# Regrouping the queries of a sequence pair in an early-fusion attention kernel on one core

## The chip, the core and the metric

One NeuronCore of one Trainium2 chip runs the whole kernel as one program. The metric is the device time of that program in microseconds (us); lower is better. TensorE (PE) multiplies and transposes, VectorE (DVE), ScalarE (ACT) and GpSimd (POOL) work beside it, and SyncE (SP) issues most of the DMAs. `PEld` in the profile is TensorE's weight load, which overlaps its matmuls.

## The reference, cut to what matters

```python
h = tok(x)                              # 16 sequences x 64 image tokens, width 256
h = concatenate([h, txt], axis=1)       # + 128 text tokens: 192 tokens a sequence
# attention on layernorm(h), 16 heads of 16 columns
w = floor(24 + (120 - 24) * scale)      # scale is a sigmoid, computed from the input
half = w // 2                           # at most 60
scores = einsum(q, k) / 4
band = abs(idx[:, None] - idx[None, :]) <= half
attn = softmax(where(band, scores, -1e30))
out = attn @ v, then per head @ W_o, then @ Wfc + bfc
h = h + out
# then a router with 8 experts, top 1, on layernorm(h): gelu(x @ W1 + b1) @ W2 + b2
h = h + gate * expert(layernorm(h))
```

The band matters here. Token 0 to 63 of a sequence is image, 64 to 127 the first half of its text (called ta below), 128 to 191 the second half (tb). No query looks further than 60 tokens, so an image query needs keys only of the image and ta, a tb query only keys of ta and tb, and a ta query can need all 192.

## The kernel before, in words

**Pairs and tiles.** The attention part goes over 8 pairs of sequences (`NP`). A pair has 384 tokens, held as three tiles of 128 rows: T0 is the 128 text tokens of the first sequence, T1 those of the second, TI the 64 image tokens of both. The tile decides how many keys a query row is given: rows of T0 and T1 get 192 keys, rows of TI get 128 (image and ta of their own sequence). The program says 384 and 256 for these, because two heads (an even and an odd one) lie side by side in a PSUM row.

**Steps.** A pair has six steps `j`, two for each tile (`t, m = divmod(j, 2)`; m is a half of the heads: 8 of 16). Each step has three parts on TensorE. `scores(k)` (L729) writes the band mask into four PSUM banks `S[g]` by 16 small matmuls of 32x32 with an identity (L741), and adds q times k to it: for T0 and T1 four calls with 128 query columns and 384 moving columns (L749), for TI 16 calls with 64 query columns and 128 moving columns (L758, L761). `values(k - 2)` (L783) multiplies the turned probabilities with v: for T0, T1 eight calls with 128 columns (L796) and eight with 64 (L800), for TI 16 calls with 64 (L806). `turns(k - 1)` (L766) transposes the probabilities: twelve 128x128 transposes into four PSUM tiles for 192 keys (L773), eight into two tiles for 128 keys (L778). `halves(k)` (L107) says 4 or 2. An fp32 matmul call is two instructions in the profile, a transpose or a bf16 matmul one.

**The other engines in a step.** DVE takes the row maximum of each `S[g]` (L1171, four a step), ACT the exponentials (L966, eight a step), which go to `prob`. `scores(k)` waits for all exponentials of step k - 1 (`exped`), as the banks are the same. The transposed probabilities are copied from PSUM to `probT` in as many copies as there are PSUM tiles: the first by ACT (L973, L975), the others by DVE (L1178, L1180). ACT copies the result of `values` (L983).

**Fills.** Between these parts stand the pair's other matmuls, in an order written out by hand: `FILLS` (L71) gives for step j and place A, B or C the fills and the pair they belong to (shift -1, 0, +1 or +2). IMG is the patch embedding (L649), drained by DVE at L1129; XT transposes the normalised tokens; Q, K (L663) and V (L668) are the projections, K drained by DVE at L1140 and L1145, V at L1162 and L1164; TT turns the attention output (L690), ONT turns it again (L694), FC is the output projection (L701), whose residual and statistics DVE does (L1202 to L1207); RK is the router's ranking (L707 to L712). `FIRST` (L82) is what is done ahead of step 0 and `LAST` (L86) what follows the last step. Every fill, every `values` result and every turned tile takes the next of four PSUM banks (`RING`, L89), and waits until the one four places earlier is drained; in `LAST` the ring has two banks.

**Once a pair, on DVE.** `route` (L1215) at the end of step 5, `ln1` (L1082; the statistics of the next pair's tokens, L1091, L1094) and `place_tokens` (L1235) at the end of step 0, all ahead of the maxima of the step that follows. POOL normalises the next pair's tokens after `ln1` (L1466), adds a bias to them (L1471, which increments `hb_ready`), and normalises the attention result (L1480).

**DMA.** SP's queue loads the text of pair P + 2 (`load_text`, L505 to L511; two DMAs), moves halves of v to the partitions on which they are needed (`place_text_v`, `place_image_v`; six a pair), and writes the rows of a pair (`rows_to_dram`; four a pair). Each waits in SP's queue in program order.

**After the attention.** The expert part handles 31 tiles of 128 tokens (L864, L879), from about 320 us to the end. Its first tiles are woven into `LAST`.

```python
def halves(k):
    return 4 if k % 6 < 4 else 2
```

## Time and profile before

| | |
|---|---|
| median of 3 runs | 567.9 us (566.61 to 569.32) |
| the profiled execution | 568.92 us, of which 566.8 us are the span of the trace |
| TensorE busy (matmul, weight load) | 530.2 us (94%), 444.4 us (78%) |
| DVE, ACT, POOL busy | 304.0 us (54%), 261.3 us (46%), 211.5 us (37%) |
| TensorE in the chain that ended last | 75%; DVE 13%, ACT 5% |
| the text of a pair, issue to landing (median) | 5.6 us |
| DMA | 71.99 MB, 127 GB/s mean |

The time of an execution is a little more than its span. Busy times are sums over the span and share no bound: an engine can be busy for long and still not be what the end waits for. The kernel has two parts with different limits, the attention (to about 320 us) and the experts, so the shares have to be read by stretches of time. The granted clock of TensorE is 1.00 of 2.4 GHz in most slices of the page.

### The profile page before, as it was taken

The page shows a single profiled execution, that of the slowest core. Times are in us where ns is not written, and L with a number is a line of the kernel's source. Part 1 is how long each engine was busy: PE and PEld are TensorE (multiplying, and loading weights), DVE is VectorE, ACT ScalarE, POOL GpSimd, SP SyncE. Part 2 cuts the span into 40 slices and gives each one's busy share as a digit, 9 for nine tenths or more (in the row PEclk, how much of TensorE's full clock was granted, in tenths as well). Part 3 has the DMA queues.
Part 4 walks back from the last instruction along what each step waited for, and adds up shares of the span by engine and source line. Part 5 has one row for each costly group of instructions (what it writes and reads, how often), then busy time and mean ns, then how long its engine had stood idle before and what let it go on. Part 6 is the DMA issues. An engine that isn't in the chain of part 4 may idle for free.

```text
span 566.8 us, 16453 instructions
## 1 busy us (share of the span) xinstructions
PE 530.2 (94%) x6071; PEld 444.4 (78%) x6072; DVE 304.0 (54%) x907; ACT 261.3 (46%) x842; POOL 211.5 (37%) x299
## 2 busy tenths in 40 slices
PE   6989999999999999998999899999999999999992
PEld 3767778678677676785867698889999999999981
DVE  4666787977978878879888636211111111111110
ACT  1356575564755755646656744243222333223330
POOL 5640254452642734616444236422222222222211
PEclk8989999999999999999999999999999999999997
DMA  7381311323123113331157321785555556555100
GB/s 252 112 324 43 108 45 28 103 43 96 53 45 110 41 29 104 44 110 40 26 172 254 140 94 39 248 319 188 197 197 204 202 197 204 197 193 205 60 12 0
DMA packets 28048, 71.99 MB, mean 127 GB/s; under 512 B 9599, under 2 KB 15744, under 8 KB 22738
## 3 DMA queue, kind: packets, MB, share of 16 engines
q1 hardware_dynamic: 22274, 58.24, 31.4%
q0 software_dynamic: 4736, 11.31, 6.6%
q10 hardware_dynamic: 976, 1.58, 0.9%
q8 instruction: 42, 0.69, 0.5%
q14 instruction: 20, 0.16, 0.1%
HBM read 59.22 MB, written 10.59 MB: 123 GB/s over the span
## 4 chain that ended last, share of the span: by engine, by line
PE 75%; DVE 13%; ACT 5%; issue 2%; DMA 1%; POOL 1%; SPq 0%; DVEq 0%; POOLq 0%
PE bank L864 19%; PE bank L879 19%; PE bank L663 6%; PE bank L773 5%; PE bank L649 4%; PE bank L668 3%; ACT prob L966 3%; PE bank L749 3%; DVE nmax L1171 3%; PE bank L796 3%; PE bank L701 3%; PE bank L741 2%; DMA w_sb<-in_patches 1%; PE bank L778 1%; PE bank L800 1%
## 5 line engine op out<-in xcount | busy, mean ns | idle before, releaser
L966 ACT ACTIVATE prob<-bank,nmax 128x192 f32<-128x192 f32 (+1 forms) x384 | 130.2, 429 | 85.1 <-DVE nmax L1171 85.1
L1040 ACT ACTIVATE hidT<-bank,w_sb 128x128 f32<-128x128 f32 x248 | 70.7, 368 | 150.1 <-PE bank L864 146.2
L864 PEld LDWEIGHTS bank<-tokT,w_sb 128*128 128x128 f32 x992 | 115.6, 192 | 3.7 <-issue 2.2
L864 PE MATMUL bank<-tokT,w_sb 128*128 128x128 f32 x992 | 116.3, 275 | 1.8 <-DVE probT L1180 1.1
L879 PE MATMUL bank<-w_sb,hidT 128*128 x496 | 112.8, 380 | 2.8 <-DVE y_sb L1406 2.8
L879 PEld LDWEIGHTS bank<-w_sb,hidT 128*128 128x128 f32 x496 | 91.7, 190 | 14.8 <-issue 3.7
L1171 DVE TENSOR_REDUCE nmax<-bank 128x2 f32<-128x384 f32 (+1 forms) x192 | 84.8, 504 | 20.9 <-PE bank L749 17.1
L1567 POOL DMA_INDIRECT out<-y_sb,tmeta x31 | 31.1, 1004 | 140.5 <-DVE y_sb L1406 137.3
L773 PE MATMUL bank<-cst,prob 128*128 128x128 f32 x384 | 57.8, 283 | 4.1 <-ACT probT L973 3.1
L1313 DVE COPY tokT<-bank 128x256 f32<-128x256 f32 x29 | 12.3, 424 | 87.0 <-PE bank L829 86.9
L773 PEld LDWEIGHTS bank<-cst,prob 128*128 128x128 f32 x384 | 42.4, 141 | 16.2 <-ACT probT L973 5.7
L663 PE MATMUL bank<-xT,wqkv_sb 128*128 128x128 f32 x384 | 52.2, 280 | 2.3 <-ACT xT L996 1.2
L663 PEld LDWEIGHTS bank<-xT,wqkv_sb 128*128 128x128 f32 x384 | 46.3, 191 | 5.6 <-issue 1.6
L1178 DVE COPY probT<-bank 128x384 f32<-128x384 f32 x96 | 49.5, 544 | 1.9 <-PE bank L773 1.8
L1406 DVE SCALAR_TENSOR_TENSOR y_sb<-bank,tmeta,y_sb 128x256 f32<-128x256 f32 x31 | 15.0, 484 | 62.7 <-PE bank L879 62.6
L1475 POOL TENSOR_SCALAR rstd<-mv 128x1 f32<-128x1 f32 x24 | 5.8, 242 | 111.9 <-DVE mv L1207 111.9
L1512 POOL DMA_INDIRECT rows_sb<-rows_scratch,tmeta x31 | 30.5, 982 | 18.4 <-issue 8.5
L1480 POOL TENSOR_SCALAR hx<-hx,mv,rstd 128x256 f32<-128x256 f32 x24 | 29.7, 1239 | 1.7
L1466 POOL TENSOR_SCALAR xhat<-h,mv,rstd 128x256 f32<-128x256 f32 x24 | 30.0, 1259 | 1.1 <-POOL std L1462 0.2
L649 PE MATMUL bank<-w_sb 128*128 128x256 f32 x96 | 24.8, 413 | 4.2 <-DMA w_sb<-in_patches 4.2
L1505 POOL DMA_INDIRECT slot_table<-meta,slot_i x24 | 24.4, 1016 | 6.6 <-issue 6.1
L668 PE MATMUL bank<-wqkv_sb,xT 128*128 128x264 f32 x96 | 25.4, 387 | 0.0
(200 smaller groups left out, 704.7 us busy)
## 6 DMA issues: line engine op xcount, KB each, us to landing
w_sb<-in_w SPq DMA_DIRECT2D x31, 1028.0 KB, 4.6
w_sb<-in_w SPq DMA_DIRECT2D x8, 1024.0 KB, 5.0
rows_scratch<-hx SPq DMA_DIRECT2D x16, 256.0 KB, 2.3
w_sb<-in_patches SPq DMA_DIRECT2D x1, 2304.0 KB, 8.1
h<-in_txt SPq DMA_DIRECT2D x16, 128.0 KB, 5.6
rows_scratch<-hx SPq DMA_DIRECT2D x16, 128.0 KB, 2.4
b_bc<-in_b SPq DMA_DIRECT2D x1, 1024.0 KB, 10.4
w_sb<-in_w_tok ACTq DMA_DIRECT2D x2, 384.0 KB, 4.6
```

The source lines that it names most:

```text
L649: last = mm(ps[:, 0:D], patch_sb[:, P, k, :], wtok_sb[:, k, :], start=(k == 0), stop=(k == KD - 1))
L663: last = mm(dst, wqkv_sb[:, k, c + 128 * m:c + 128 * m + 128], xT[:, k, 128 * t:128 * t + 128], start=(k == 0), stop=(k == 1))
L668: last = mm(ps[:, 0:DE], xT[:, k, 128 * t:128 * t + 128], wqkv_sb[:, k, 2 * D:3 * D + E], start=(k == 0), stop=(k == 1))
L773: last = nc.tensor.transpose(ps[:, 128 * c:128 * c + 128], prob[:, k % 2, g, 128 * c:128 * c + 128], eye)
L864: last = mm(up_ps[r][n][:, 128 * (f % 4):128 * (f % 4) + 128], w1_sb[:, c, k * FF + 128 * f:k * FF + 128 * f + 128], tokT[:, r, k, :], sta ...
L879: last = mm(dst, hidT[:, r, k, :], w2_sb[:, bass.ds(e, 1), k, :].rearrange("p a n -> p (a n)"), start=(k == 0), stop=(k == FT - 1))
L966: last = a_(prob[:, k % 2, g, c], S[g][:, c], ACT.Exp, bias=nmax[:, g, i:i + 1])
L1040: last = a_(hidT[:, r, f, :], up_ps[r][n][:, 128 * (f % 4):128 * (f % 4) + 128], ACT.Gelu, bias=w1_sb[:, c, 2 * FF + f:2 * FF + f + 1])
L1171: v.tensor_reduce(nmax[:, g, :], S[g][:, 0:2 * n].rearrange("p (a n) -> p a n", a=2), AXX, ALU.max, negate=True).then_inc(maxed, 1)
L1178: last = v.tensor_copy(probT[:, g, :], bank_of(key)[:, 0:384])
L1512: q.indirect_dma_start(rows_sb[:, t, :], None, rows_dram[0:EARLY_BATCHES * SEQ, :] if early else rows_dram, bass.IndirectOffsetOnAxis(ap=t ...
L1567: q.indirect_dma_start(out, bass.IndirectOffsetOnAxis(ap=tmeta[:, u, 0:1], axis=0), y_sb[:, r, :], None, bounds_check=TOK - 1, oob_is_err= ...
```

## The change

The three tiles of a pair are cut differently. X0 is image and tb of the first sequence, X1 tb and image of the second, TA the ta half of both. Rows of X0 and X1 get 128 keys, rows of TA get 192. `halves` is turned round, so a pair has four steps with 128 keys and two with 192. All q-times-k calls now have 64 query columns: eight a step, with 256 or 384 moving columns. All `values` calls have 64 columns: 16 a step for X0, X1 and 32 for TA. As tiles now consist of two half tiles of different origin, the image rows and V of X0 and X1 are drained by two DVE instructions of 64 partitions, the text of a pair is loaded by four DMAs and the rows of a pair are written by six. The text load waits for `hb_ready` 3P instead of 3P - 1 (of that pair's number P). The mask has 896 columns instead of 640, in three pieces, and `FIRST` and `LAST` change. In `FILLS` only the names change: X0, X1 and TA stand where T0, T1 and TI stood.

```diff
-T0, T1, TI = 0, 1, 2
+X0, X1, TA = 0, 1, 2
...
-FIRST = [("IMG", 0, 0), ("XT", 0, T0), ("XT", 0, T1), ("K", 0, T0), ("Q", 0, T0), ("K", 0, T1), ("Q", 0, T1),
-         ("XT", 0, TI), ("K", 0, TI), ("V", 0, T0)]
+FIRST = [("IMG", 0, 0), ("XT", 0, TA), ("K", 0, TA), ("V", 0, TA), ("XT", 0, X0), ("K", 0, X0), ("Q", 0, X0),
+         ("XT", 0, X1)]
-LAST = [("TT", NP - 1, T1), ("PV", STEPS - 2), ("TR", STEPS - 1, 0), ("TR", STEPS - 1, 1), ("PV", STEPS - 1),
+LAST = [("TT", NP - 1, X1), ("PV", STEPS - 2)] + [("TR", STEPS - 1, g) for g in range(4)] + [("PV", STEPS - 1),
...
-        r += {(0, "B"): [("V", 0, TI)], (0, "C"): [("IMG", 1, 0), ("WU", 0, 0)],
+        r += {(0, "B"): [("V", 0, X0)], (0, "C"): [("IMG", 1, 0), ("WU", 0, 0)],
...
 def halves(k):
-    return 4 if k % 6 < 4 else 2
+    return 2 if k % 6 < 4 else 4
...
+            def text_rows(P):
+                for b in range(2):
+                    sp.dma_start(h[64 * b:64 * b + 64, TA, :], txt[2 * P + b, 0:64, :]).then_inc(text_in[TA], 16)
+                sp.dma_start(h[64:128, X0, :], txt[2 * P, 64:128, :]).then_inc(text_in[X0], 16)
+                sp.dma_start(h[0:64, X1, :], txt[2 * P + 1, 64:128, :]).then_inc(text_in[X1], 16)
...
             def load_text(P):
                 sp.wait_ge(xhat_ready, 3 * P)
-                sp.wait_ge(hb_ready, 3 * P - 1)
-                for b in range(2):
-                    sp.dma_start(h[:, b, :], txt[2 * P + b]).then_inc(text_in[b], 16)
+                sp.wait_ge(hb_ready, 3 * P)
+                text_rows(P)
...
             def rows_to_dram(P, t):
+                for half in range(2):
...
+                    sp.dma_start(rows_dram[r:r + 64, :], hx[64 * half:64 * half + 64, t, :]).then_inc(rows_out[t], 16)
...
             def scores(k):
-                lo, n = (0, 384) if t < TI else (384, 256)
+                lo, n = M_AT[t], 256 if t < TA else 384
...
-                    for g in range(4):
-                        r = slice(32 * g, 32 * g + 32)
-                        mm(S[g][:, 0:384], qT[r, m, 128 * t:128 * t + 128], z[r, t, m, :], start=False, stop=True)\
-                            .then_inc(scored, 1)
...
+                for g in range(4):
+                    r = slice(32 * g, 32 * g + 32)
+                    for half in range(2):
+                        q = qT[r, m, 128 * t + 64 * half:128 * t + 64 * half + 64]
+                        o = S[g][64 * half:64 * half + 64, 0:n]
+                        if t < TA:
+                            keys = z[r, :, t, m, 64 * half:64 * half + 128]
+                            last = mm(o.rearrange("p (a n) -> p a n", a=2), q, keys, start=False, stop=True)
+                        else:
+                            last = mm(o.rearrange("p (a n) -> p a n", a=2), q, z[r, :, half, m, 0:192], start=False,
+                                      stop=True)
+                    last.then_inc(scored, 1)
...
             def values(k):
+                    for half in range(2):
+                        o = slice(128 * s + 64 * half, 128 * s + 64 * half + 64)
                         for g, jj, r in heads:
...
+                            last = mm(ps[r:r + HD + 1, o], v[:, b, kind + jj, 4 * m + g, :],
+                                      probT[:, g, 128 * chunk + 64 * half:128 * chunk + 64 * half + 64], start=True,
+                                      stop=True)
+                        for g, jj, r in heads if t == TA else ():
+                            last = mm(ps[r:r + HD + 1, o], v[:, half, V_LEFT_ODD if jj else V_LEFT_EVEN, 4 * m + g, :],
+                                      probT[:, g, 128 + 64 * half:192 + 64 * half], start=False, stop=True,
+                                      skip_group_check=True)
...
             def image_rows(key):
-                drained_inc(v.tensor_tensor(h[:, TI, :], bank_of(key)[:, 0:D], posb_bc[:, :], ALU.add), key)
+                v.tensor_tensor(h[0:64, X0, :], bank_of(key)[0:64, 0:D], posb_bc[0:64, :], ALU.add)
+                drained_inc(v.tensor_tensor(h[64:128, X1, :], bank_of(key)[64:128, 0:D], posb_bc[64:128, :], ALU.add),
+                            key)
...
             def v_out(key):
+                for half in range(2):
+                    r = slice(64 * half, 64 * half + 64)
+                    b, lo = (half, V_TT) if t == TA else (t, V_IT if half == t else V_TT)
+                    v.tensor_tensor(vb[r, b, lo:lo + 2, :, 0:HD], ps[r, :, :, :], bias[r, :, :, :], ALU.add)
...
             for key in FIRST:
-                if key == ("XT", 0, T0):
-                    ln1(0, [TI])
+                if key == ("XT", 0, TA):
+                    ln1(0, [X0, X1])
...
+                if k == 0:
+                    masks(TA)
```

## Rows read from the trace of the kernel before

**Rows 1.** Busy time by engine, 40 to 310 us; PE, PEld, DVE, ACT, POOL, clock, DMA

```profile
40.00:310.00 270.00, 258.84 (x4003) 200.84 (x4002) 218.09 (x653) 164.74 (x530) 114.64 (x174) 1.00 0.29 80
```

**Rows 2.** Timeline of PE, a step with 192 keys; start, length (us), what

```profile
150.39 0.39 PE L741 MATMUL bank<-mask_rows,eye_b 32*32 32x384 bf16 x16
150.71 0.93 PE L749 MATMUL bank<-kz_odd,qT 32*128 32x384 f32 x8
151.57 0.41 PE L796 MATMUL bank<-probT,v_odd 128*17 128x128 f32 x8
...
152.35 0.88 PE L773 MATMUL bank<-cst,prob 128*128 128x128 f32 x6
153.06 1.06 PE L668 MATMUL bank<-wqkv_sb,xT 128*128 128x264 f32 x4
```

**Rows 3.** Timeline of PE, scores, values and turns with 128 keys

```profile
162.34 0.33 PE L741 MATMUL bank<-mask_rows,eye_b 32*32 32x256 bf16 x16
162.60 0.47 PE L761 MATMUL bank<-kz_odd,qT 32*64 32x128 f32 x16
162.87 0.42 PE L758 MATMUL bank<-kz_odd,qT 32*64 32x128 f32 x16
163.22 0.41 PE L796 MATMUL bank<-probT,v_odd 128*17 128x128 f32 x8
...
177.39 0.64 PE L806 MATMUL bank<-probT,v_odd 128*17 128x64 f32 x32
177.96 0.66 PE L778 MATMUL bank<-cst,prob 128*128 128x128 f32 x4
178.46 1.06 PE L663 MATMUL bank<-xT,wqkv_sb 128*128 128x128 f32 x8
179.35 0.60 PE L778 MATMUL bank<-cst,prob 128*128 128x128 f32 x4
179.79 0.38 PE L694 MATMUL bank<-cst,on 128*128 128x128 f32 x2
```

**Rows 4.** Timeline of PE, window of 162.59 to 162.66 us alone

```profile
162.60 0.36 PE L761 MATMUL bank<-kz_odd,qT 32*64 32x128 f32 x8
```

**Rows 5.** Timeline of PE, the last pair: its third and its sixth step begin

```profile
299.76 0.39 PE L741 MATMUL bank<-mask_rows,eye_b 32*32 32x384 bf16 x16 [0.26 <-ACT prob L966]
...
315.30 0.39 PE L741 MATMUL bank<-mask_rows,eye_b 32*32 32x256 bf16 x16 [0.26 <-ACT prob L966]
```

**Rows 6.** DVE and ACT groups, 40 to 350 us; count, busy us, mean ns, idle before

```profile
L1171 DVE TENSOR_REDUCE nmax<-bank 128x2 f32<-128x384 f32 x116 | 56.4, 549 | 15.8 <-PE bank L749 15.0
L1178 DVE COPY probT<-bank 128x384 f32<-128x384 f32 x93 | 48.0, 544 | 1.9 <-PE bank L773 1.8
L1171 DVE TENSOR_REDUCE nmax<-bank 128x2 f32<-128x256 f32 x64 | 22.6, 414 | 3.0 <-PE bank L758 2.9
L1180 DVE COPY probT<-bank 128x512 f32<-128x512 f32 x16 | 10.9, 679 | 3.0 <-PE bank L778 3.0
...
L1162 DVE TENSOR_TENSOR v_odd<-bank,bv_bc 64x256 f32<-64x256 f32 x8 | 3.3, 407 | 0.1
...
L966 ACT ACTIVATE prob<-bank,nmax 128x192 f32<-128x192 f32 x238 | 85.1, 448 | 48.2 <-DVE nmax L1171 48.2
L966 ACT ACTIVATE prob<-bank,nmax 128x128 f32<-128x128 f32 x128 | 39.0, 395 | 26.7 <-DVE nmax L1171 26.7
```

**Rows 7.** Timeline of PE, from the last step of a pair to the third of the next

```profile
138.38 0.60 PE L690 MATMUL bank<-cst,oT 128*128 128x128 f32 x4
...
149.15 0.55 PE L773 MATMUL bank<-cst,prob 128*128 128x128 f32 x3 [0.46 <-ACT probT L973]
```

**Rows 8.** Timelines of POOL and DVE: the bias and its next statistics

```profile
165.28 0.72 POOL L1471 TENSOR_TENSOR hb<-h,bfc_bc 128x256 f32<-128x256 f32 x1
...
181.23 1.07 DVE L1091 BATCH_NORM_STATS2 stats<-h 128x6 f32<-128x256 f32 x3
```

**Rows 9.** Timeline of PE, the first tokens of the second pair

```profile
35.76 0.41 PE L654 MATMUL bank<-cst,xhat 128*128 128x128 f32 x2 [2.09 <-POOL xhat L1466]
```

More of the change, by code:

```diff
@@ L157, in constants @@
     c[:, C_REGION:C_REGION + 8] = REGION * np.arange(8)
-    c[:, C_TOK] = p + IMG - 2 * SEQ
-    c[:, C_TOK + 1] = p + IMG - SEQ
-    c[:, C_TOK + 2] = np.where(p < IMG, p - 2 * SEQ, p - IMG - SEQ)
+    c[:, C_TOK] = np.where(p < 64, p, p + 64) - 2 * SEQ
+    c[:, C_TOK + 1] = np.where(p < 64, p + 128, p - 64) - SEQ
+    c[:, C_TOK + 2] = np.where(p < 64, p + 64 - 2 * SEQ, p - SEQ)
     c[:, C_PAD] = TOK
@@ L176, in distances @@
 def distances():
-    p = np.arange(128)
-    c = np.zeros((128, 640), np.float32)
-    img, ta = np.arange(IMG), IMG + np.arange(64)
-    txt = IMG + np.arange(TXT)
-    keys_t = np.concatenate([txt, img, img, txt])
-    keys_i = np.concatenate([ta, img, img, ta])
-    c[:, 0:384] = 2 * abs((IMG + p)[:, None] - keys_t[None, :])
-    c[:, 384:640] = 2 * abs((p % IMG)[:, None] - keys_i[None, :])
+    img, ta, tb = np.arange(64), 64 + np.arange(64), 128 + np.arange(64)
+    c = np.zeros((128, M_ALL), np.float32)
+    left, right = np.concatenate([img, ta, tb]), np.concatenate([tb, ta, img])
+    for lo, upper, lower, keys_u, keys_l in ((0, img, tb, left[:128], left[64:]), (256, tb, img, right[:128], right[64:]),
+                                             (512, ta, ta, left, right)):
+        n = 2 * len(keys_u)
+        c[:64, lo:lo + n] = 2 * abs(upper[:, None] - np.tile(keys_u, 2)[None, :])
+        c[64:, lo:lo + n] = 2 * abs(lower[:, None] - np.tile(keys_l, 2)[None, :])
     return c
@@ L377, in fusion_kernel @@
         experts_in = sem("experts_in")
-        text_in = [sem(f"text_in{i}") for i in range(2)]
+        text_in = [sem(f"text_in{i}") for i in range(3)]
         filled = sem("filled")
@@ L816, in _ @@
                     pe.wait_ge(const_in, 32)
-                if key == ("K", 0, T0):
+                if key == ("K", 0, TA):
                     pe.wait_ge(proj_in, 32)
@@ L896, in _ @@
             L = NP - 1
-            fill(("TT", L, T1))
+            fill(("TT", L, X1))
             pe.wait_ge(early_ready, 1)
@@ L1009, in _ @@
             for key in FIRST:
-                if key == ("Q", 0, T0):
+                if key == ("XT", 0, X0):
                     act.wait_ge(set_dve, 3)
@@ L1095, in ln1 @@
                 last.then_inc(ln1_stats, 1)
-            ln1(0, [T0, T1])
+            ln1(0, [TA])
             dve.wait_ge(last_rstd, 1)
@@ L1198, in residual @@
                 dve.wait_ge(hb_ready, 3 * P + t + 1)
-                wait(dve, rows_out[t], (32 if t == TI else 16) * P)
+                wait(dve, rows_out[t], 32 * P)
                 wait(dve, logits_ready, P)
@@ L1286, in _, with masks @@
             dist4 = dist_sb.rearrange("p (c n) -> p c n", c=4)
+            def masks(t):
+                lo, hi = M_AT[t], M_AT[t + 1] if t < TA else M_ALL
+                v.tensor_scalar(mask_rows[:, :, lo:hi], dist4[:, :, lo:hi], width, BIG, ALU.is_gt, ALU.mult)\
+                    .then_inc(set_dve, 1)
             for key in FIRST:
-                if key == ("XT", 0, T0):
-                    ln1(0, [TI])
+                if key == ("XT", 0, TA):
+                    ln1(0, [X0, X1])
                     dve.wait_ge(set_pe, 1)
```

264 lines of the change are left out of this document (115 added, 149 removed).

## The prediction, made blind

> **What bounds the kernel now.** I read the busy time by stretch first, then the waits, then the timelines of TensorE, DVE and ACT over one pair. From 40 to 310 us, where only the attention runs, TensorE is busy for 258.8 of 270 us and holds its full clock, DVE for 218.1, ACT for 164.7 [rows 1]. So TensorE sets the pace nearly everywhere, and 11.2 us of waiting are left in this stretch. A start-to-start reading of its timeline prices each part better than the busy lengths, which overlap. From the third step of the fourth pair (150.39) to the third step of the last (299.76) four pairs go by: 37.34 us a pair [rows 2, 5].
>
> The waits are not spread evenly. From the TT fill that opens a pair (138.38) to its third step (150.39) it takes 12.0 us [rows 7, 2]. Ahead of the maxima of the first step DVE has the image rows, `route` and `norm_out`, and ahead of those of the second the copies, `ln1` and `place_tokens`. TensorE catches up with it and stands still, in the row of 149.15 for 0.46 us behind a copy [rows 7]. The remaining 25.3 us of a pair are TensorE's.
>
> **TensorE's work, before.** A step with 192 keys: mask 0.32, q times k 0.86, values 0.78, turns 2 x 0.71 = 1.42 (150.39, 150.71, 151.57, 152.35, 153.06): 3.38 us [rows 2]. A step with 128 keys: mask 0.26, q times k 0.62 (162.34, 162.60, 163.22), values 0.57 (177.39 to 177.96), turns 0.50 + 0.44 = 0.94: 2.39 us [rows 3]. A pair: 4 x 3.38 + 2 x 2.39 = 18.3 us; the rest are fills, which the change leaves as they are.
>
> **After, part by part.**
> - Turns: the same shapes, with four steps of 0.94 and two of 1.42. Before 7.56, now 6.60: -0.96 us a pair.
> - q times k: 64 query columns and 256 or 384 moving ones, a shape that the trace lacks. Eight tiles of 32x64 are in flight within 0.07 us [rows 4], so the two halves of a row group do run beside each other. The 0.62 us of the 128-key step are four such rounds of 128 columns, the 0.86 us of the other two rounds of 384 with four tiles each. Through both: 0.94 ns a column and 0.14 us once. Two rounds of 256 are 512 columns, 0.62 us; two of 384 are 0.86 us. With the masks, a step costs what one with as many keys costs today, 0.88 and 1.18: -0.60 us a pair. The bounds: 0.57 us (0.86 scaled with the columns) and 1.10 (no overlap of the halves, below).
> - Values: X steps as the TI steps now, 0.57 instead of 0.78. TA needs 32 calls of 64 columns, twice what took 0.57: at most 1.14, at least 0.78 as the 192-key step today. I take 1.05, near the upper end, as these are the same instructions and only the start and the end are paid once. 4 x 0.57 + 2 x 1.05 = 4.38 against 4.26: +0.12 us.
>
> Sum: -1.44 us a pair on TensorE.
>
> **Where it falls.** Values run two steps late and turns one step late. In the 25.3 us (third step to the end of the sixth) turns go down in three steps and up in one (-0.96), values down in four (-0.84), scores down twice and up twice (0): -1.8. In the 12.0 us stretch TensorE gets +0.36 (TA's values twice, +0.96; scores -0.60; turns 0). There DVE and ACT lead, so I walk them too: image rows as two instructions of 64 partitions, 0.41 us each whatever the partitions, +0.4; three copies of 0.544 for one of 0.679, +0.95; four maxima at 0.414 for 0.549, -0.54; in the second step the first maximum and eight exponentials (0.395 for 0.448), -0.55 [rows 6]. That is +0.3. So 12.0 becomes 12.3, and a pair saves 1.5.
>
> The cover in the rest: DVE has one copy of 0.679 for three of 0.544 in three steps, so it has room for V's extra instruction (+0.4 in two steps). The sixth step is the tight one: maxima +0.54, copies +0.95, V +0.4 on DVE. It catches up while TensorE does the 12 IMG matmuls; without that cover these 1.9 us come onto the path (rival B).
>
> **DMAs.** Two more for text and two more for rows a pair, in SP's queue. The text load now waits for POOL's third bias, which ends at 166.0, and is needed at 181.2 [rows 8]: 15 us are left for the load. Behind it in the queue are TA's rows and the next V placement, whose readers are two steps off. I cost both at nothing; if the cover is gone, `ln1` is late and with it XT of the next pair.
>
> **First and last pair.** Ahead of step 0, K and Q of the second text tile leave `FIRST` (a projection is 0.89, 178.46 to 179.35 [rows 3]), and one tile fewer needs only text. But X0 needs the image, so the chain IMG, DVE, POOL, XT sets the first scores, as it sets TI's keys now; and the two fills come back in the first two steps, where 2.09 us of waiting [rows 9] can take one in. Between -1.8 and +3 (idle time of TensorE, a lower clock after it, the third mask on DVE); I take 0. The first pair gets the -1.8 from its third step on. In the last pair there are few fills: three steps take 15.54 us and begin behind an exponential [rows 5]. With 128 keys that chain is 0.55 shorter by the groups, and once 0.55 longer: between -0.6 and -1.5, I take -1.0. Then +0.3 for its first stretch, +0.57 in its last step (scores +0.30, turns +0.48, values -0.21), and in `LAST` +0.48 for turns, +0.96 for values and about 0.6, as the third and fourth turned tile wait for a copy on a ring of two banks. Last pair: +1.9.
>
> **Sum.** -1.8 (first) - 6 x 1.5 (the six between) + 1.9 (last) = -8.9 us. The profiled execution of 568.9 us (span 566.8) becomes 560.0; the median of the runs shown is 1.0 lower, so 559.0.
>
> **Rivals.**
> - **B, evacuation leads.** For: DVE at 81% [rows 1], and three steps in a row (sixth, first, second) where its load rises or stays. If the exponentials' saving doesn't count in the 12.0 us stretch and the maxima of its first step start late anyway, it grows by 1.34, and if 0.5 of the sixth step's 1.9 is not covered, a pair saves nothing (-1.8 + 1.34 + 0.5). With -1.8 and +1.9 outside: 568. Against: the four other steps become lighter on DVE by about 1 us each. The Trainium skill (TensorEngine Tiling (Array Packing), PSUM Bottleneck) says that tiling speeds up TensorE but not the evacuation of PSUM, whose copies may become the bottleneck. By that rule the gain would stay in TensorE and the time near this rival's; the trace agrees with it only for the stretch at a pair's start.
> - **C, waits shrink too.** With fewer copies and banks to wait for, half of the 11.2 us [rows 1] go as well: 553.
> - **D, slower.** The two halves of a row group read different columns of the same partitions of q. If they took turns over 256 or 384 columns, q times k would be four rounds: 1.10 for 0.62 and 1.58 for 0.86, +3.4 us a pair. Eight pairs: +27 - 9, so 586. It decides from 0.19 us more for each q times k (1.1 us over six steps). Against it stand the eight tiles in flight [rows 4].
> - **E.** That the change doesn't do what it says: the turned tiles would stay 20 a pair and not 16. The diff leaves no room for it.
>
> **How the numbers follow.** Forecast 0.62, with a range of its own from 554 to 564.5; C 0.18; B 0.15; D 0.03, E and the rest 0.02. About 0.5%, 2.8 us, is what a measurement can tell from no change: faster means below 565.1. Faster: forecast, C and a part of B, 0.87; same 0.09; slower 0.04. The range is from 552 to 565.5: the start's and the last pair's bounds and C below, half of B above.
>
> **What would show it.** Between the third steps of two pairs 35.8 us instead of 37.3. The mask's start to the values' start: 0.88 and 1.18 us as today. Values of TA 1.05. From a pair's TT to its third step 12.3, with TensorE waiting for DVE or ACT; all else 23.5. The hand-over to the experts about 2 us longer. I am wrong if q times k with 256 columns takes over 0.8, if `ln1` waits for text, or if TensorE waits more in the last step of a pair than at the beginning of the next.

## The result, and the profile after

The changed kernel takes 565.26 us (median of 19 runs, 562.28 to 569.77), the one before 568.86 us (19 runs). The ratio is 0.9948, interval 0.9928 to 0.9967: 3.6 us less where 8.9 were forecast, at the upper edge of the range. Measured again (after_again) the same kernel gave 564.89 against 568.73 us, ratio 0.993 (0.990 to 0.996). The profiled execution of after took 563.14 us, its span is 561.3 us.

The busy time by engine from 40 to 310 us in after (columns as in [rows 1]), and below it one steady pair of after, from its first mask to the next pair's (136.32 to 172.53), and the same pair of before (138.91 to 176.22):

```profile
40.00:310.00 270.00, 253.59 (x4554) 193.64 (x4542) 214.18 (x660) 165.13 (x544) 120.27 (x186) 1.00 0.32 91
```

```profile
136.32:172.53 36.21, 34.87 (x618) 26.77 (x618) 29.41 (x93) 22.03 (x73) 17.49 (x27) 1.00 0.25 68
```

```profile
138.91:176.22 37.31, 36.18 (x561) 28.13 (x560) 30.50 (x94) 22.64 (x73) 17.56 (x27) 1.00 0.25 66
```

TensorE's work in a pair fell by 1.31 us (36.18 to 34.87), close to the 1.44 of the forecast. Its waiting rose from 1.13 to 1.34 us. A steady pair is 1.10 us shorter (37.31 to 36.21), not 1.5. Over the whole stretch from 40 to 310 us TensorE stands still for 16.4 us (270 - 253.59) where it was 11.2, so rival C, by which half of the waiting would go, did not come.

The parts cost nearly what was said. The timeline of TensorE in after (start, length, what): the values of one X step, scores and values of the next, then the scores of a TA step, then the start and end of TA's values.

```profile
149.18 0.64 PE L799 MATMUL bank<-probT,v_odd 128*17 128x64 f32 x32
149.75 0.66 PE L776 MATMUL bank<-cst,prob 128*128 128x128 f32 x4
...
153.58 0.33 PE L746 MATMUL bank<-mask_rows,eye_b 32*32 32x256 bf16 x16
153.84 0.69 PE L758 MATMUL bank<-kz_odd,qT 32*64 32x256 f32 x16
154.45 0.73 PE L799 MATMUL bank<-probT,v_odd 128*17 128x64 f32 x32
155.12 0.66 PE L776 MATMUL bank<-cst,prob 128*128 128x128 f32 x4
...
158.58 0.38 PE L746 MATMUL bank<-mask_rows,eye_b 32*32 32x384 bf16 x16
158.89 0.90 PE L760 MATMUL bank<-kz_odd,qT 32*64 32x384 f32 x16
159.72 0.36 PE L799 MATMUL bank<-probT,v_odd 128*17 128x64 f32 x12
```

```profile
137.20 0.31 PE L799 MATMUL bank<-probT,v_even 128*17 128x64 f32 x8
...
138.22 0.87 PE L771 MATMUL bank<-cst,prob 128*128 128x128 f32 x6
```

Mask and q times k together: 0.87 us (153.58 to 154.45) and 1.14 (158.58 to 159.72), forecast 0.88 and 1.18. TA's values: 1.02 (137.20 to 138.22), forecast 1.05. Values of an X step: 0.57 (149.18 to 149.75) as forecast, but 0.67 in the pair's fourth step (154.45 to 155.12). The halves of a row group do run beside each other.

**Where the time is lost in a pair.** The stretch from the TT fill to the third step on DVE and TensorE:

```profile
135.99 0.42 DVE L1131 TENSOR_TENSOR h<-bank,posb_bc 64x256 f32<-64x256 f32 x1 [1.03 <-PE bank L654]
136.42 0.43 DVE L1132 TENSOR_TENSOR h<-bank,posb_bc 64x256 f32<-64x256 f32 x1
136.88 0.18 DVE L1216 TENSOR_REDUCE r_mx<-r_lg 128x3 f32<-128x24 f32 x1
...
138.34 0.42 DVE L1188 TENSOR_TENSOR on<-bank,rinv 128x256 f32<-128x256 f32 x1
138.68 1.41 DVE L1169 TENSOR_REDUCE nmax<-bank 128x2 f32<-128x256 f32 x4
```

```profile
135.79 0.60 PE L695 MATMUL bank<-cst,oT 128*128 128x128 f32 x4
...
140.99 0.55 PE L771 MATMUL bank<-cst,prob 128*128 128x128 f32 x3 [0.35 <-ACT probT L970]
...
148.30 0.33 PE L746 MATMUL bank<-mask_rows,eye_b 32*32 32x256 bf16 x16 [0.38 <-ACT prob L963]
...
152.49 1.16 PE L668 MATMUL bank<-xT,wqkv_sb 128*128 128x128 f32 x8 [0.32 <-DVE r_old L1163]
```

In before the image rows are one instruction of 128 partitions, as long as each of the two here; below it the first maxima of before:

```profile
138.58 0.42 DVE L1129 TENSOR_TENSOR h<-bank,posb_bc 128x256 f32<-128x256 f32 x1 [1.16 <-PE bank L649]
...
140.59 1.94 DVE L1171 TENSOR_REDUCE nmax<-bank 128x2 f32<-128x384 f32 x4
```

The maxima begin 2.89 us after the TT fill (135.79 to 138.68); before it was 2.21 (138.38 to 140.59). TensorE waits 0.35 and 0.38 us for ACT, which waits for these maxima and those of the next step. The stretch to the third step takes 12.5 us (135.79 to 148.30); before 12.0 [rows 7, 2], forecast 12.3. And in the third step there is a wait that before did not have: Q waits 0.32 us at 152.49 for the end of V's evacuation, whose two halves take 0.86 us together in after, where before one instruction took 0.42:

```profile
151.34 0.86 DVE L1162 TENSOR_TENSOR v_odd<-bank,bv_bc 64x256 f32<-64x256 f32 x2 [0.67 <-PE bank L673]
152.21 0.23 DVE L1163 TENSOR_SCALAR r_old<-bank,std 128x8 f32<-128x8 f32 x1
```

```profile
154.16 0.42 DVE L1164 TENSOR_TENSOR v_odd<-bank,bv_bc 128x256 f32<-128x256 f32 x1
```

The rest of the pair takes 23.7 us, forecast 23.5.

**The start.** TensorE in after (from X0's tokens to the second step), and the granted clock by stretch (PE, PEld, DVE, ACT, POOL, clock) of before and of after:

```profile
20.14 0.66 PE L659 MATMUL bank<-cst,xhat 128*128 128x128 f32 x2 [1.14 <-POOL xhat L1473]
21.37 3.75 PE L668 MATMUL bank<-xT,wqkv_sb 128*128 128x128 f32 x16 [0.57 <-ACT xT L993]
24.92 0.63 PE L659 MATMUL bank<-cst,xhat 128*128 128x128 f32 x2
25.48 0.44 PE L746 MATMUL bank<-mask_rows,eye_b 32*32 32x256 bf16 x16
...
26.93 1.16 PE L668 MATMUL bank<-xT,wqkv_sb 128*128 128x128 f32 x8
27.93 1.06 PE L673 MATMUL bank<-wqkv_sb,xT 128*128 128x264 f32 x4
28.82 2.75 PE L654 MATMUL bank<-w_sb 128*128 128x256 f32 x12
...
33.12 1.14 PE L668 MATMUL bank<-xT,wqkv_sb 128*128 128x128 f32 x8
34.18 0.33 PE L746 MATMUL bank<-mask_rows,eye_b 32*32 32x256 bf16 x16
```

```profile
38.34 0.41 PE L659 MATMUL bank<-cst,xhat 128*128 128x128 f32 x2 [2.19 <-POOL xhat L1473]
```

```profile
14.00:20.00 6.00, 5.65 (x33) 4.49 (x32) 3.04 (x12) 1.20 (x5) 2.01 (x5) 0.81 0.70 210
20.00:26.00 6.00, 5.14 (x53) 3.77 (x52) 3.84 (x10) 1.19 (x5) 5.85 (x10) 1.00 0.18 51
```

```profile
14.00:20.00 6.00, 4.44 (x14) 3.12 (x14) 4.87 (x18) 0.59 (x2) 2.39 (x5) 0.50 0.82 245
20.00:26.00 6.00, 5.29 (x44) 4.39 (x52) 3.42 (x9) 1.22 (x4) 5.94 (x8) 0.50 0.08 23
```

The first scores begin at 25.48, not earlier than the 24.44 of before, though two projections fewer stand ahead of them. From 14 to 26 us TensorE runs at 1.2 GHz (0.50), where before it had 0.81 and 1.00. X0's tokens wait 1.14 us for POOL, and K and Q of X0 then take 3.55 us (21.37 to 24.92). The two projections come back in the first step (26.93 and 33.12): 8.70 us (25.48 to 34.18) instead of 6.53. The second step is 0.72 us shorter (4.50 for 5.22). The wait for POOL that should take one of them in has not become shorter, 2.19 us at 38.34 where it was 2.09 [rows 9].

The whole, as starts of steps in the masks' rows (us). The last column is after_again less before, from the profiled execution of the repeated measurement.

| | before | after | difference | forecast | after_again |
|---|---|---|---|---|---|
| start to third step of the first pair | 36.19 | 38.68 | +2.5 | 0 | +2.3 |
| from there to the second pair | 27.50 | 24.24 | -3.3 | -1.8 | -1.9 |
| six pairs | 224.22 | 216.85 | -7.4 | -9.0 | -8.2 |
| last pair and experts | 278.9 | 281.5 | +2.6 | +1.9 | +3.8 |
| span | 566.8 | 561.3 | -5.5 | -8.9 | -4.0 |

The profiled execution of after lies 2.1 us below the median of its runs, that of before at it; so 5.5 is more than the 3.6 of the medians.

### The profile page after: what moved, and what is told of

Read it like the earlier page. It is cut to its first block, busy times and chain, and to the rows that moved or that the text cites. A ratio compares the mean times of both kernels' runs of the same rounds, so it can differ in the third digit from the quotient of the medians.

```text
span 561.3 us, 17335 instructions
## 1 busy us (share of the span) xinstructions
PE 520.3 (93%) x6519; PEld 434.5 (77%) x6520; DVE 295.3 (53%) x899; ACT 257.4 (46%) x843; POOL 211.2 (38%) x299
## 4 chain that ended last, share of the span: by engine, by line
PE 65%; DVE 18%; ACT 6%; POOL 3%; issue 3%; DMA 2%; SPq 1%; DVEq 0%; POOLq 0%
PE bank L861 19%; PE bank L876 19%; PE bank L668 4%; ACT prob L963 4%; PE bank L654 3%; PE bank L673 3%; DVE nmax L1169 3%; PE bank L799 2%; PE bank L706 2%; PE bank L771 2%; PE bank L758 2%; PE bank L776 2%; DVE probT L1176 1%; PE bank L746 1%; POOL xhat L1473 1%
## 5 line engine op out<-in xcount | busy, mean ns | idle before, releaser
L963 ACT ACTIVATE prob<-bank,nmax 128x128 f32<-128x128 f32 (+1 forms) x384 | 123.6, 412 | 72.8 <-DVE nmax L1169 72.8
L1169 DVE TENSOR_REDUCE nmax<-bank 128x2 f32<-128x256 f32 (+1 forms) x192 | 76.4, 459 | 19.7 <-PE bank L758 16.5
L668 PE MATMUL bank<-xT,wqkv_sb 128*128 128x128 f32 x384 | 55.5, 290 | 3.7 <-DVE r_old L1163 1.6
L1317 DVE COPY tokT<-bank 128x256 f32<-128x256 f32 x29 | 12.3, 423 | 87.0 <-PE bank L826 86.9
L668 PEld LDWEIGHTS bank<-xT,wqkv_sb 128*128 128x128 f32 x384 | 48.9, 200 | 9.0 <-DVE r_old L1163 2.8
L776 PE MATMUL bank<-cst,prob 128*128 128x128 f32 x256 | 39.9, 280 | 0.0
L776 PEld LDWEIGHTS bank<-cst,prob 128*128 128x128 f32 x256 | 29.1, 141 | 6.4 <-issue 1.0
L771 PE MATMUL bank<-cst,prob 128*128 128x128 f32 x192 | 29.5, 282 | 2.9 <-ACT probT L970 2.1
L771 PEld LDWEIGHTS bank<-cst,prob 128*128 128x128 f32 x192 | 20.9, 141 | 9.0 <-ACT probT L970 4.1
```

What stands on the lines that cost most here:

```text
L668: last = mm(dst, wqkv_sb[:, k, c + 128 * m:c + 128 * m + 128], xT[:, k, 128 * t:128 * t + 128], start=(k == 0), stop=(k == 1))
L771: last = nc.tensor.transpose(ps[:, 128 * c:128 * c + 128], prob[:, k % 2, g, 128 * c:128 * c + 128], eye)
L776: last = nc.tensor.transpose(ps[:, 128 * c:128 * c + 128], prob[:, k % 2, 2 * g + c // 2, 128 * (c % 2):128 * (c % 2) + 128], eye)
L963: last = a_(prob[:, k % 2, g, c], S[g][:, c], ACT.Exp, bias=nmax[:, g, i:i + 1])
L1169: v.tensor_reduce(nmax[:, g, :], S[g][:, 0:2 * n].rearrange("p (a n) -> p a n", a=2), AXX, ALU.max, negate=True).then_inc(maxed, 1)
```

## The experiments

The kernels of one group ran on one chip, with the kernel before beside them; between groups the ratios are what to compare. Where a profile is read, "pair" is the fourth pair, from its first mask to the next pair's (36.21 us in after), and "last pair" the time from its first mask to that of its sixth step (28.50 us in after).

**First group: the kernel before 568.83 us.**

`no_left` leaves out TA's values of the middle chunk:

```diff
-                        for g, jj, r in heads if t == TA else ():
+                        for g, jj, r in ():
```

> The changed kernel without the second 16 of the 32 values calls of each TA step: the 64 keys of the middle chunk are left out of the values of TA's queries. TensorE has 0.45 us less in the first and in the second step of a pair. Theory 1 (DVE leads there): from TT to the third step 12.3 to 12.5 us as before, the saving turns into waiting, and the whole is 0.5 to 2 us faster, from the last pair's two values alone 0.9. Theory 2 (TensorE leads): a pair is 0.9 us shorter, 35.3, and the whole 7 to 8 us faster than the changed kernel.

Pair 36.11 us (36.21 in after), the two that follow 36.20 as in after, although TensorE has about 0.45 us less to do in each of two steps. Whole: 561.58 us (ratio 0.989, 0.986 to 0.993). The steady pair is as theory 1 says: work of TensorE taken out of the stretch that DVE leads is worth 0.1 us at most. The total fell by 2.0 to 3.1 us by the ratios, as much as or more than theory 1 allows. In the profiled execution 2.6 us less stand in the last pair (25.86 instead of 28.50), 1.7 of them in its third step, where after has a stop that is told below.

`one_drain` leaves out one of the two half evacuations of the image rows and of the values of both X tiles (the other half keeps what an earlier pair left):

```diff
+                if P == 0:
                 v.tensor_tensor(h[0:64, X0, :], ...)
...
-                for half in range(2):
+                for half in range(2) if t == TA or P < 2 else (1,):
```

> The changed kernel with one DVE instruction of 64 partitions instead of two for the image rows (from the second pair on) and for V of X0 and X1 (from the third pair on); the other half of these rows is left as it was. Theory 1 (the pair's first stretch is led by DVE, and the fill after V waits for V's drain): from a pair's TT to its third step 12.0 us instead of 12.5, the third step 5.0 instead of 5.3, a pair 35.4 instead of 36.2, the whole 4 to 6 us faster than the changed kernel. Theory 2 (TensorE's own work is what fills a pair): a pair stays at 36.2 within 0.15 us and the time within 1 us.

560.29 us, ratio 0.9853 (0.9823 to 0.9884); pair 35.25, stretch to the third step 12.07, third step 4.85: theory 1. By the ratios that is 4.4 to 5.4 us below the changed kernel (0.993 and 0.9948), about the size of what is missing.

`act_copy` gives one more of the turned groups to ACT:

```diff
 # ACT, between exps(k, 2) and exps(k, 3)
+                if len(second) == 2:
+                    probs_out(second[0])
...
 # DVE
-                for key in second:
+                for key in second[-1:]:
```

> The changed kernel with the third of four turned tiles copied by ACT, before its fourth exponentials, and not by DVE (first and sixth step of a pair). Theory 1 (DVE leads the first stretch): place_tokens and the maxima of the second step come 0.45 us earlier, the stretch from TT to the third step 12.0 to 12.1 instead of 12.5, a pair 35.7 to 35.8, the whole 2.5 to 3.5 us faster than the changed kernel. Theory 2 (ACT and its exponentials lead it): the copy of 0.52 us delays the last exponentials of the step by as much, the stretch stays or grows, and the time is the same or up to 3 us slower.

562.31 us, ratio 0.9894 (0.9868 to 0.992), by the ratios 2.0 to 3.1 us below the changed kernel. The pair is 36.11, only 0.1 shorter, and not the 35.7 to 35.8 expected. Where the rest lies is not shown: the profiled execution has a second pair of 34.47 for 34.79 and a last one of 27.33 for 28.50, but a seventh of 35.21 for 34.84, and its span (561.0 us) is only 0.3 below that of after.

`keep_busy` adds 28 bf16 matmuls without a reader to the start, in TensorE's idle places:

```diff
+            def keep_busy(n):
+                for i in range(n):
+                    mm(bank[0][:, :].rearrange(...), ones_b[:, :], wide_ones, start=True, stop=True)
```

> The changed kernel with 10, 2, 14 and 2 more bf16 matmuls of 512 columns into a PSUM bank that nothing reads yet, at the four places before the first scores where TensorE stands still. Theory 1 (the start lost time to TensorE's lower clock, which the profile grants from about 13 to 27 us): the 16 K and Q instructions of X0 take 1.8 us instead of 3.75, the first scores begin at about 23.4 us instead of 25.5, the third step at about 36.3 instead of 38.7, and the whole is 2 to 2.5 us faster than the changed kernel, about 562.8 where that is 565.3. Theory 2 (the start is held by DMA, DVE and POOL, and the clock costs nothing): the third step begins at 38.5 to 38.9 and the time is that of the changed kernel within 0.5 us.

566.13 us, ratio 0.9938 (0.9909 to 0.9967): no gain. In the profiled execution the granted clock is 1.00 from 14 to 26 us, and K and Q of X0 take 1.86 us instead of 3.55:

```profile
22.34 2.02 PE L668 MATMUL bank<-xT,wqkv_sb 128*128 128x128 f32 x16
24.20 0.38 PE L659 MATMUL bank<-cst,xhat 128*128 128x128 f32 x2
24.51 0.33 PE L746 MATMUL bank<-mask_rows,eye_b 32*32 32x256 bf16 x16
```

The third step of the first pair begins 1.0 us earlier (37.69), where theory 1 expected 2.4 (36.3). That step then takes 8.20 us at a mean granted clock of 0.64, where after has 5.87 at 1.00. But after_again, without any added work, has 7.27 us at 0.77 there, and this execution took 570.82 us, 4.7 more than its median. So it is not shown that the added matmuls moved the low clock into the third step; shown is that the runs as a whole gain nothing.

**Second group: the kernel before 568.73 us.**

`after_again` is the changed kernel as it is.

> The changed kernel unaltered, beside the three below on the same chip. Both theories: ratio to the kernel before 0.993 to 0.997 (0.9948 measured), a steady pair 36.2 us from third step to third step. What differs between this execution and the first one in the first, the third, the seventh and the last pair is chance, and tells how far one profiled execution can be trusted there; theory 1 (the per-pair terms decide) expects the fourth to the sixth pair to agree within 0.05 us, and the first, the third and the last to differ by up to 1 us each.

564.89 us. Fourth to sixth pair: 36.19, 36.22, 36.19 (after: 36.21, 36.21, 36.19). Third pair 37.82 for 38.61, last 28.84 for 28.50, first 38.36 for 37.44. Of the 0.9 us in the first pair, 1.4 more are in its third step (7.27 us at a granted clock of 0.77, for 5.87 at 1.00) and 0.5 less in its first.

`before_split` splits the same evacuations in the kernel before:

```diff
-                drained_inc(v.tensor_tensor(h[:, TI, :], ...), key)
+                v.tensor_tensor(h[0:64, TI, :], ...)
+                drained_inc(v.tensor_tensor(h[64:128, TI, :], ...), key)
...
-                    v.tensor_tensor(vb[:, t, V_TXT:V_TXT + 2, :, 0:HD], ps, bias, ALU.add)
+                    for half in range(2):
+                        r = slice(64 * half, 64 * half + 64)
+                        v.tensor_tensor(vb[r, t, V_TXT:V_TXT + 2, :, 0:HD], ps[r, :, :, :], bias[r, :, :, :], ALU.add)
```

> The kernel before, with the image rows of a pair and the values of both text tiles evacuated by two instructions of 64 partitions each instead of one of 128; nothing else. Theory 1 (the extra evacuation instructions come onto the path, above all ahead of the maxima of a pair's first step): from the TT fill to the third step 12.5 to 12.7 us instead of 12.0, a pair 37.8 to 38.2 instead of 37.31, the time 3 to 6 us longer (ratio 1.005 to 1.011). Theory 2 (they are hidden behind TensorE, and what the changed kernel lacks is lost elsewhere): a pair 37.3 to 37.4, ratio 0.999 to 1.002.

577.94 us, ratio 1.0148 (1.0113 to 1.0182): 9.2 us longer, more than theory 1 expected. The window of the pair:

```profile
142.00:180.54 38.54, 36.70 (x562) 28.11 (x561) 32.05 (x97) 22.81 (x73) 17.52 (x27) 1.00 0.23 64
```

Three extra instructions give DVE 1.55 us more (30.50 to 32.05) and the pair 1.23 (37.31 to 38.54): 0.69 in its first step, 0.53 in its third. About a fifth of it is hidden, in a kernel where DVE is busy for 81%.

`chain_first` puts DVE's statistics of the first text tile behind the chain that makes the band's width:

```diff
-            ln1(0, [TA])
             dve.wait_ge(last_rstd, 1)
...
                             ALU.mult).then_inc(set_dve, 1)
+            ln1(0, [TA])
```

> The changed kernel, with DVE's statistics of the first text tile behind the chain of 2.7 us that makes the signal (it ends at 13.2 us in the changed kernel) instead of ahead of it. Theory 1 (the start's evacuations on DVE set the first scores): first scores at 23.5 to 24.7 instead of 25.5 us, and the fourth step and the end earlier by 0.8 to 1.8 us. Theory 2 (what is won at the start is paid back in a stretch at 1.2 GHz a little later, as with the added matmuls): first scores earlier, fourth step at 44.5 plus or minus 0.5, the end the same within 0.5 us.

565.15 us, against 564.89 for after_again: nothing. In the profiled execution the first scores are at 24.87 and the fourth step at 43.67 (after 44.55, after_again 45.72), although XT of the shared tile now waited 3.09 us for POOL; the runs as a whole show no gain. Theory 2's end, by another way than it names.

`all_three` adds to this the edit of act_copy and, for the last step,

```diff
+        if n > main and key[0] == "TR" and key[2] >= 2:
+            b = 4 + key[2]
```

> The changed kernel with three edits: ACT copies the third of a 128-key step's four turned groups, the last step's third and fourth turned tile go to two banks of their own, and the start's order as in chain_first. If the 3.1 us of the ACT copy hold on this chip too, with 0.5 for the banks and 0 to 1.5 for the start: 3.5 to 5 us less than after_again, ratio to the kernel before 0.985 to 0.989. Rival (its gain was chance of the chip and the clock, since its steady pair was only 0.10 us shorter): 1 to 2 us less than after_again, ratio 0.991 to 0.993.

560.45 us, ratio 0.9872 (0.983 to 0.992): 4.4 us below after_again. As chain_first brings nothing, this belongs to the other two edits, which no run takes apart; the last pair is 25.91 us.

**Third group: the kernel before 569.17 us.**

`route_early` and, the same edit in the kernel before, `before_route`:

```diff
+                if j == 5 and P:
+                    route(P - 1)
                 for key in fills(P, j, "C"):
                     drain(key)
-                if j == 5 and P:
-                    route(P - 1)
```

> The changed kernel, with DVE's six small router operations of a pair (1.05 us) ahead of the image rows instead of behind them, where DVE stands idle for 1.03 us. Nothing is left out or added. Theory 1 (DVE leads from the TT fill to the third step): first maxima 1.9 us after the TT fill instead of 2.9, TensorE's two waits of 0.35 and 0.38 us in this stretch go, a pair 35.5 to 35.7 instead of 36.20, the time 3 to 4.5 us below the changed kernel (ratio to the kernel before 0.985 to 0.989). Theory 2 (TensorE sets the pace there, the maxima have slack): a pair 36.1 to 36.2, ratio 0.993 to 0.996.

> The kernel before with the same one edit (router operations ahead of the image rows). Theory 1: DVE leads this stretch in the kernel before as well, though its maxima begin 0.68 us earlier there; TensorE's waits in it are the 0.46 us at 149.15 and little else, so a pair 36.8 to 37.1 instead of 37.31 and the time 1 to 3 us shorter (ratio 0.994 to 0.998). Theory 2: no difference, ratio 0.999 to 1.001.

route_early: 562.56 us, ratio 0.9895 (0.9863 to 0.9927), pair 35.76, 0.45 less. before_route: 566.99 us, ratio 0.9963 (0.9941 to 0.9984), pair 37.12, 0.19 less. The timelines of DVE and TensorE in route_early show why it is 0.45 and no more:

```profile
136.09 0.17 DVE L1216 TENSOR_REDUCE r_mx<-r_lg 128x3 f32<-128x24 f32 x1
...
137.20 0.42 DVE L1131 TENSOR_TENSOR h<-bank,posb_bc 64x256 f32<-64x256 f32 x1
...
138.72 1.40 DVE L1169 TENSOR_REDUCE nmax<-bank 128x2 f32<-128x256 f32 x4
```

```profile
137.00 0.60 PE L695 MATMUL bank<-cst,oT 128*128 128x128 f32 x4
...
142.62 1.16 PE L668 MATMUL bank<-xT,wqkv_sb 128*128 128x128 f32 x8 [0.20 <-DVE probT L1176]
```

The maxima come 1.72 us after the TT fill instead of 2.89. Then TensorE, waiting for 0.2 us only, sets the first step (6.18 us for 6.62); the rest of what DVE saves there is slack. The second step is as long as before (5.35 us), and TensorE's wait at its end is too (0.37 for 0.38): ahead of its maxima DVE has `ln1` and `place_tokens`, which the edit leaves where they are. Theory 1 expected both waits to go; one did.

`q_later`:

```diff
-    (3, "A"): [("Q", TA, 0)], (3, "B"): [("FC", TA, -1)],
+    (3, "A"): [("FC", TA, -1)], (3, "B"): [("Q", TA, 0)],
```

> The changed kernel, with the Q projection of the shared tile and the FC of the pair before exchanged in a pair's fourth step, so that Q has one more bank between itself and V, for whose evacuation it waits 0.32 us. Theory 1 (this wait is on the path): from the third to the fourth step 4.95 us instead of 5.28, a pair 35.9, the time 1.5 to 2.5 us below the changed kernel. Rival (the FC, now first, waits for ACT's copy of the ONT tile of the step before, or the wait moves on to the next fill): 5.2 to 5.4 us, no difference.

568.74 us, ratio 0.9994 (0.9975 to 1.0013), pair 36.96: by the ratios 2.6 to 3.6 us more than the changed kernel. Third to fourth step is 5.83 us for 5.28. The rival's mechanism was right and its size larger than thought, so this run does not price the wait of 0.32 us; v_one does. In TensorE's timeline the 0.32 us wait is gone and a longer one stands in its place:

```profile
153.87 1.13 PE L706 MATMUL bank<-wf_sb,onT 128*128 128x264 f32 x4 [0.90 <-ACT onT L999]
```

`best_no_q` puts route_early, act_copy and the two banks of all_three together.

> The changed kernel with three edits: the router operations ahead of the image rows, the third of a 128-key step's four turned groups copied by ACT, the last step's third and fourth turned tile in banks of their own. By theory 1, 3 to 4.5 us of the first and 3 to 4.4 of the other two (all_three, whose start brought nothing by itself), partly the same waits of TensorE in the first stretch: 6 to 8 us below the changed kernel, 557 to 559 us, ratio to the kernel before 0.979 to 0.983. If the steady pair is bound by TensorE once the first wait is gone (35.4 to 35.5 us), no more than that.

559.75 us, ratio 0.9836 (0.9809 to 0.9863), pair 35.46: the lowest time of the study, by the ratios 5.3 to 6.4 us below the changed kernel (0.993 and 0.9948). That is short of the 6 to 8 us expected, but not because the edits give back the same waits of a steady pair: there they do more together (0.75) than apart (0.45 and 0.10). Where the rest is missing is not shown.

**Fourth group: the kernel before 569.32 us.** `image_one` and `v_one` are one_drain taken apart, the first with its upper edit alone, the second with its lower one; one execution each.

> The changed kernel, with the image rows of every pair but the first evacuated by one instruction of 64 partitions instead of two; the image half of one tile is left as the pair before left it. Theory 1 (each of the two split evacuations costs its own part): first step of a pair 6.19 us instead of 6.62, all else as in the changed kernel, a pair 35.75 to 35.8. Rival (the two share one wait, and either alone gives back most of the 0.95): 35.3 to 35.5.

> The changed kernel, with the values of the two X tiles of every pair but the first two evacuated by one instruction of 64 partitions instead of two; one half of their rows is left as it was. Theory 1: third step 4.85 us instead of 5.28, fourth 4.91 instead of 5.00, first and second as in the changed kernel, a pair 35.65 to 35.75. Rival as in image_one: 35.3 to 35.5.

image_one: pair 35.77, first step 6.20 for 6.62. v_one: pair 35.70, third step 4.85 for 5.28 and fourth 4.91 for 5.00. In v_one's timeline Q comes without a wait:

```profile
153.43 0.38 PE L659 MATMUL bank<-cst,xhat 128*128 128x128 f32 x2
153.69 1.16 PE L668 MATMUL bank<-xT,wqkv_sb 128*128 128x128 f32 x8
```

0.44 + 0.51 is, within 0.01, the 0.96 us of one_drain: two separate losses, as theory 1 says. The image's extra instruction (0.42 us) comes onto the path whole; V's two extra ones (0.43 each) do with 0.51 of 0.86.

`text_first` and, with it in best_no_q, `best_text`:

```diff
+            text_rows(0)
             sp.dma_start(patch_sb[:, 0, :, :], patches[:, 0, :, :]).then_inc(patch_in[0], 16)
-            text_rows(0)
```

> The changed kernel, with the four text loads of the first pair ahead of the image patches in SP's queue, as in the kernel before. Theory 1 (the order of these loads costs the start: text statistics at 9.9 instead of 8.8 us, and a TensorE that stands idle ahead of 1.2 GHz): first scores at 24.4 to 25.0 instead of 25.5 to 25.7, third step of the first pair at 36.5 to 37.5 instead of 38.5, granted clock over the whole run 0.983 to 0.985 instead of 0.975 to 0.980, the time 1.5 to 3 us below the changed kernel (ratio to the kernel before 0.987 to 0.991). Rival (X0's chain through the image, DVE and POOL sets the start whatever lands first): third step at 38 to 39, the time the same within 1 us.

> best_no_q with the text loads first as well. If theory 1 of text_first holds: 1.5 to 3 us below best_no_q, ratio to the kernel before 0.978 to 0.981. If its rival holds: 0.982 to 0.985.

text_first: 566.8 us, ratio 0.9951 (0.992 to 0.998); first scores at 27.61, third step at 40.55, two us later than in after. Theory 1 is refuted: with the image's load later, the first scores are later. The time is that of the changed kernel within the noise (0.9948 and 0.993), as the rival says, though its third step was to come at 38 to 39. The two us seen at the start of one profiled execution don't show in the medians. best_text: 562.74 us, ratio 0.9867 (0.9827 to 0.9908), no better than best_no_q.

## Why the prediction came out too low

**Right: the work, the direction and the bound.** Scores, values and turns were priced within 0.04 us each (but for the 0.10 of the fourth step's values, which v_one doesn't have: 0.57), and TensorE's work in a pair fell by 1.31 for 1.44. DVE, not TensorE, leads from the TT fill to the third step; no_left shows it from one side and route_early, for the first step, from the other. Rival D (halves that take turns) is refuted by 0.61 us for q times k (153.84 to 154.45). Rival B has the right mechanism, evacuations on the path, but not the place: the sixth step grew by 0.49 us (7.50 to 7.99), no more than TensorE's own work in it, so the 1.9 us that it feared there were covered. No wait of TensorE or DVE from 40 to 310 us is put down to the text's load, which the forecast took as covered.

**Wrong: V's evacuation in two halves, taken at nothing.** The forecast gave the image rows 0.4 us inside the first stretch, and the runs say 0.44: this term was right. But it said of V's extra instruction that DVE "has room" for it, and the runs say 0.51 us a pair (v_one). That is more than the 0.4 us by which the steady pair missed the forecast; other terms give a little back. one_drain without both has a pair of 35.25 us, 2.06 less than before, where the forecast without its 0.4 has 1.9 (TensorE's waits shrink there from 1.13 to 0.81 us, a part of rival C). That its 560.29 us in all come within 1.3 us of the forecast is chance: it leaves out the image's 0.4 us, which the forecast has, and keeps the loss of the start, which the forecast lacks. In the first stretch 12.5 us stand against 12.3 forecast and 12.07 (one_drain) against 11.9, so there 0.2 us of the saving on maxima and exponentials did not come. DVE was busy for about four fifths of a pair, and its spare time is not where the extra instruction stands. The image's second half delays `route`, `norm_out` and the four maxima behind them; V's second half ends just after the bank that Q needs is asked for. The bank ring made this worse: a step with two turned tiles instead of four uses fewer banks, so Q stands closer behind V in the ring. The sentence on V had looked at DVE's load in three steps, and not at who waits for that one bank. I had also listed a loss of banks only for `LAST`.

The Trainium skill (TensorEngine Tiling (Array Packing), PSUM Bottleneck) says that after tiling the evacuation of PSUM may become the bottleneck, and names ScalarE beside VectorE for it. Here the evacuation in halves costs 0.96 of 2.06 us a pair; giving ScalarE one more copy is worth 0.10 us in a steady pair by itself (act_copy) and 0.30 on top of route_early (best_no_q, 35.46 for 35.76).

**Wrong: the start, taken at 0.** It costs 2.3 to 2.5 us up to the third step, the largest part of what is missing. In after, 1.0 us of it is there at the first scores, where two projections fewer were to give up to 1.8 us. The chain to them runs through the image, as the forecast said, but X0's tokens wait for POOL and its K and Q then run at 1.2 GHz; at 2.4 GHz they take 1.7 us less (keep_busy), of which its first scores come 1.0 earlier. The other 1.5 us are the projections that came back. The wait of 2.09 us is for POOL, whose work hangs on the IMG fill of the next pair. One projection (26.93) stands ahead of that fill and pushes the release back with it: the fill starts 3.34 us after the first scores (28.82) and not 2.16 (26.60 in before). The other (33.12) stands behind the fill and is taken in, as the forecast said of one: from the fill to the XT that waits are 9.16 us before (26.60 to 35.76) and 9.52 after (28.82 to 38.34), with 1.06 us of projection added. (The wait itself is as long as it was because the scores and turns in that stretch are 0.7 us shorter and POOL's part is 0.4 us later.) The step that failed is the price: one projection uncovered and nothing gained ahead of the first scores add up to more than 0. The bound of +3 held it, the value taken did not.

**Partly: the clock.** Over all runs of the second group the mean granted clock is 0.985 for before (median of 21 runs) and 0.978 for the changed kernel (12 runs), which by twice the distance to 1 is an estimate of 17 and 25 us at 1.2 instead of 2.4 GHz. keep_busy has 0.984 and gains nothing, so these 8 us are not simply a loss that could be had back. How much of the 5.3 us between forecast and measurement is the clock's stays open.

**The last pair** was mis-sized by little: +2.6 and +3.8 for 1.9. Its third and fourth step do take less where no stop falls into them (4.76 and 4.52 us in all_three, 5.50 and 5.16 before). In after they take 6.18 and 5.12. Each holds a stop for which the profile names no reason, the first one of 1.07 us in the middle of q times k, the second one of 0.80 us in its values:

```profile
293.34 0.66 PE L758 MATMUL bank<-kz_odd,qT 32*64 32x256 f32 x9 [1.07 <-issue]
```

**The sum.** Of the shortfall in the profiled spans (3.4 us), the start has 2.5, the six pairs 1.6, the last pair 0.7, and the first pair gives 1.5 back. That is luck of this execution: before ran its third step at a mean granted clock of 0.79 (7.96 us), after at 1.00 (5.87), and in after_again, with 0.77 there (7.27 us), the first pair gives back 0.1. By the medians 1.9 us more are missing; that is the profiled execution being a good one.

## What to carry to other kernels

- An evacuation of a PSUM bank costs DVE as much for 64 partitions as for 128 (0.42 us for the image rows either way). So a regrouping that sends the halves of a tile to different places doubles these instructions; price them by what stands behind them on the queue and by who waits for the bank, not by the engine's spare share.
- Where banks go round in a ring, fewer users between two fills bring them closer together, and a drain that was early enough can become a wait (0.32 us here).
- Before a wait is counted as cover for added work, ask whether what ends it is released ahead of or behind that work. Of two projections here, the one ahead of the release was paid for, the one behind it was not.

## What the runs showed of the hardware that was not expected

- In the third pair every profiled execution has at least one step that is longer than its twin in the next pair, the longest by 1.4 to 6.0 us: before 7.68 for 6.02, after 8.46 for 5.96, after_again 7.68, q_later 7.35, keep_busy 11.93. In after TensorE's row is put down to a move of v, whose transfers had ended some 4 us earlier, and then DVE starts an evacuation 2.2 us after its bank was filled. More than one engine stands with its data at hand. No experiment moved it and its cause is open.
- Two executions of one kernel can differ by 1.4 us in one step through the clock: the first pair's third step took 5.87 us at a mean granted clock of 1.00 in after and 7.27 at 0.77 in after_again. Of the 13 other profiled executions with the new tiles five have 5.87 us, eight 6.31 to 8.20.
- Work added for the clock's sake (keep_busy) held the granted clock at 1.00 from 14 to 26 us and did not shorten the run.
